# A vision tower on one core: images 0 to 7 take the last tree pass apart, and the closing copies, tables and banks are reordered

### What is the reference?

```python
h = tokens(x)                                     # (16, 256, 192)
h = h + attention(layernorm(h))                   # causal, 12 heads of 16
all_logits = einsum('bsd,nd->bsn', layernorm(h), weights_in)          # 21 nodes
# from the root: new_idx = clip(2 * idx + 1 + (logit > 0), 0, 20), ten steps
act = gelu(logits of the visited nodes, approximate=False)
coeff = einsum('dbs,dbsn->bsn', act, onehot(node_idx))
h = h + einsum('bsn,nd->bsd', coeff, weights_out)
```

### What does the change do?

- GpSimd scales the logits of A before it waits for those of B, in two instructions; ScalarE runs Gelu on A and B apart. The waits of the later Gelu and coefficient steps count accordingly.
- VectorE takes 1/std ahead of copy_logits(5), and the coefficients of A right after `over_sums`, ahead of the last `heads_by_row`.
- GpSimd computes the remainders of A ahead of the walk over B, and `low_parts` of A behind it.
- The X2T copy of image 15 moves from ScalarE to VectorE.
- ScalarE loads Gelu's table by a small activation ahead of logits_t(7), and takes the COT copies 0 and 1 between the split steps of B.
- VectorE adds output group 0 ahead of the coefficients of C.
- TensorE puts coefficients_t(0) ahead of logits(7), and coefficients_t(1) ahead of logits_back(7); output products use six banks in turn instead of four.

```diff
--- before.py
+++ after.py
@@ -226,7 +226,7 @@
         O_BANK = [4, 5]
         MA, MB = 6, 7
         W_BANK = [O_BANK[0], O_BANK[0], MA]
-        OUT_BANK = [2, 3, 4, 6]
+        OUT_BANK = [2, 3, 4, 6, 5, 7]
         ROWS_A, ROWS_B, ROWS_AB, ROWS_C = slice(0, NA), slice(NA, NB), slice(0, NB), slice(NB, NT)
         ADDED = ("dve", "pool", "dve", "pool", "dve", "pool", "dve", "dve")
         PAIRS = B // 2
@@ -247,7 +247,11 @@
 
         def copied(i):
 
-            return (x2d_ok, i - 9) if 10 <= i < 14 else (x2t_ok, i + 1 if i < 10 else i - 3)
+            if i < 10:
+                return (x2t_ok, i + 1)
+            if i == 14:
+                return (x2t_ok, 11)
+            return (x2d_ok, i - 9 if i < 14 else 5)
 
         def evicted(j):
 
@@ -427,22 +431,32 @@
                 causal(Image(0, B - 1), g, 0)
                 causal(Image(0, B - 1), g, 1)
 
+            def scaled(rows):
+
+                n = rows.stop - rows.start
+                pool.tensor_tensor(SL[:, rows, :], LG[:, rows, 0:NODES],
+                                   RSTD[:, rows].rearrange("p (t a) -> p t a", a=1).broadcast_to([P, n, NODES]), ALU.mult).then_inc(sl_ok, 1)
+
             pool.wait_ge(rstd_ok, 4)
             pool.wait_ge(lga_ok, 4)
+            scaled(ROWS_A)
             pool.wait_ge(lgd_ok, 2)
-            pool.tensor_tensor(SL[:, ROWS_AB, :], LG[:, ROWS_AB, 0:NODES],
-                               RSTD[:, ROWS_AB].rearrange("p (t a) -> p t a", a=1).broadcast_to([P, NB, NODES]), ALU.mult).then_inc(sl_ok, 1)
+            scaled(ROWS_B)
             normalise(Image(0, B - 1))
 
-            def low_parts(u, rows):
+            def remainders(u, rows):
 
                 pool.wait_ge(ch_ok, u)
                 pool.tensor_tensor(CR[:, rows, :], CO[:, rows, 0:NODES], C6[:, rows, 0:NODES], ALU.subtract).then_inc(cr_ok, 1)
+
+            def low_parts(u, rows):
+
                 pool.wait_ge(cm_ok, u)
                 pool.tensor_tensor(C6[:, rows, 5 * NODES:], CR[:, rows, :], C6[:, rows, 3 * NODES:4 * NODES], ALU.subtract).then_inc(c6_ok, 1)
 
             pool.tensor_scalar(GN[:, ROWS_B, :, 0], LG[:, ROWS_B, 0:NODES], 0.0, None, ALU.is_le).then_inc(gn_ok, 1)
             pool.tensor_scalar(GN[:, ROWS_B, :, 1], LG[:, ROWS_B, 0:NODES], 0.0, None, ALU.is_gt).then_inc(gn_ok, 1)
+            remainders(1, ROWS_A)
             pool.wait_ge(gn_ok, 2)
             for i, (lo, hi) in enumerate(((0, 1), (1, 3), (3, 7), (7, 10))):
                 after(pool, pw_ok, i)
@@ -450,6 +464,7 @@
                                    RE[:, ROWS_B, lo:hi].rearrange("p t (n c) -> p t n c", c=1).broadcast_to([P, NB - NA, hi - lo, 2]),
                                    GN[:, ROWS_B, lo:hi, :], ALU.mult).then_inc(pw_ok, 1)
             low_parts(1, ROWS_A)
+            remainders(2, ROWS_B)
             low_parts(2, ROWS_B)
 
             n = 0
@@ -689,7 +704,7 @@
                 step(Image(0, n), n % 2)
             last = Image(0, B - 1)
             def gelu(u, rows):
-                act.wait_ge(*((sl_ok, 1) if u == 1 else (slc_ok, 1)))
+                act.wait_ge(*((sl_ok, u) if u < 3 else (slc_ok, 1)))
                 nc.scalar.activation(GE[:, rows, :], SL[:, rows, :], ACT.Gelu).then_inc(ge_ok, 1)
 
             def high_parts(rows):
@@ -721,7 +736,7 @@
                     act.wait_ge(o_ps, j + 1)
                     n = 2 * sum(a == "pool" for a in ADDED[:k])
                     after(act, op_ok, n + j % 2 - 1)
-                    nc.scalar.copy(OC[:, j % 2, :], BANK[OUT_BANK[j % 4]][:, 0:2 * D]).then_inc(oc_ok, 1)
+                    nc.scalar.copy(OC[:, j % 2, :], BANK[OUT_BANK[j % 6]][:, 0:2 * D]).then_inc(oc_ok, 1)
 
             tokens_t(8)
             tokens_t(9)
@@ -732,20 +747,21 @@
                 exp(last, 1, v)
             deviations(4, ROWS_AB)
             logits_t(5)
-            gelu(1, ROWS_AB)
+            gelu(1, ROWS_A)
             tokens_t(14)
+            gelu(2, ROWS_B)
             logits_t(6)
             nc.scalar.activation(WARM[:, 0:1], WARM[:, 1:2], ACT.Sqrt)
             high_parts(ROWS_A)
-            tokens_t(15)
+            middle_parts(ROWS_A)
             deviations(5, ROWS_C)
-            middle_parts(ROWS_A)
+            nc.scalar.activation(WARM[:, 0:1], WARM[:, 1:2], ACT.Gelu)
             logits_t(7)
+            coefficients_t(0)
             high_parts(ROWS_B)
+            coefficients_t(1)
+            middle_parts(ROWS_B)
             gelu(3, ROWS_C)
-            middle_parts(ROWS_B)
-            coefficients_t(0)
-            coefficients_t(1)
             coefficients_t(2)
             output(1)
             coefficients_t(3)
@@ -1077,7 +1093,7 @@
                 for j in range(2 * k, 2 * k + 2):
                     dve.wait_ge(o_ps, j + 1)
                     h = HT[:, 2 * j:2 * j + 2, :].rearrange("p t d -> p (t d)")
-                    nc.vector.tensor_tensor(h, BANK[OUT_BANK[j % 4]][:, 0:2 * D], h, ALU.add).then_inc(od_ok, 1)
+                    nc.vector.tensor_tensor(h, BANK[OUT_BANK[j % 6]][:, 0:2 * D], h, ALU.add).then_inc(od_ok, 1)
 
             dve.wait_ge(mv2_ok, 2 * 12)
             variances(ROWS_AB)
@@ -1092,31 +1108,33 @@
             tokens_t(12)
             tokens_t(13)
             residual(before)
+            own_rstd(4, ROWS_AB)
             copy_logits(5)
-            own_rstd(4, ROWS_AB)
             heads_by_token(last, False)
             heads_by_token(last, True)
             over_sums(last)
+            coefficients(1, ROWS_A)
+            heads_by_row(last)
             residual_statistics(before)
-            heads_by_row(last)
-            coefficients(1, ROWS_A)
             residual(last)
             residual_statistics(last)
             dve.wait_ge(mv2_ok, 2 * B)
             variances(ROWS_C)
+            tokens_t(15)
             copy_logits(6)
             dve.wait_ge(pw_ok, 4)
             last_reach(ROWS_B)
-            coefficients(1, ROWS_B)
+            coefficients(2, ROWS_B)
             own_rstd(5, ROWS_C)
             copy_logits(7)
             dve.wait_ge(lgd_ok, 4)
             scaled(ROWS_C)
             signs(ROWS_C)
             walk(ROWS_C)
-            coefficients(2, ROWS_C)
+            output(0)
+            coefficients(3, ROWS_C)
             for k in range(NQ):
-                if ADDED[k] == "dve":
+                if ADDED[k] == "dve" and k:
                     output(k)
 
         @block.tensor
@@ -1576,17 +1594,15 @@
             project(last)
             logits_back(6)
             tokens_t(15)
-            logits(7)
-            logits_back(7)
 
             def coefficients_t(k):
                 if QD * k < NB:
                     pe.wait_ge(c6_ok, 1 if QD * k < NA else 2)
                 else:
                     pe.wait_ge(co_ok, 3)
-                if k == 0:
-                    pe.wait_ge(*copied(B - 1))
-                elif k >= 2:
+                if k < 2:
+                    pe.wait_ge(*copied(B - 2 + k))
+                else:
                     pe.wait_ge(cot_ok, k - 1)
                 for j in range(QD):
                     if QD * k < NB:
@@ -1603,22 +1619,28 @@
                         pe.wait_ge(ot_ok, 2 * B - 1)
                     elif j == 3:
                         pe.wait_ge(h2_ok, B)
-                    elif j >= 4:
-                        pe.wait_ge(*evicted(j - 4))
+                    elif j in (4, 5):
+                        pe.wait_ge(lgd_ok, j - 1)
+                    elif j >= 6:
+                        pe.wait_ge(*evicted(j - 6))
                     for t in range(2):
                         if QD * k < NB:
-                            ins = nc.tensor.matmul(BANK[OUT_BANK[j % 4]][:, t * D:(t + 1) * D],
+                            ins = nc.tensor.matmul(BANK[OUT_BANK[j % 6]][:, t * D:(t + 1) * D],
                                                    COT[k % 2][:, (2 * i + t) * P:(2 * i + t + 1) * P], W6[:, :], start=True, stop=True)
                         else:
-                            ins = nc.tensor.matmul(BANK[OUT_BANK[j % 4]][:, t * D:(t + 1) * D],
+                            ins = nc.tensor.matmul(BANK[OUT_BANK[j % 6]][:, t * D:(t + 1) * D],
                                                    CF[k % 2][:, (2 * i + t) * P:(2 * i + t + 1) * P], WEX[0:NODES, :], start=True, stop=True)
                     ins.then_inc(o_ps, 1)
 
+            coefficients_t(0)
+            logits(7)
+            coefficients_t(1)
+            logits_back(7)
             pe.wait_ge(w6_ok, 4 + PARTS)
-            for k in range(NQ):
+            output(0)
+            for k in range(2, NQ):
                 coefficients_t(k)
-                if k:
-                    output(k - 1)
+                output(k - 1)
             output(NQ - 1)
 
 
```

### Where does the old version spend its time?

One profiled execution on the slowest core, in us unless ns is written; L12 is line 12 of the kernel. 1 busy time (PEld: TensorE's weight loads), 2 busy tenths in 40 slices (PEclk: granted clock), 3 DMA queues, 4 the chain that ended last, 5 costly groups with the idle time before them and its releaser, 6 DMA issues.

```text
span 364.9 us, 8188 instructions
## 1 busy us (share of the span) xinstructions
PE 299.1 (82%) x2684; PEld 222.0 (61%) x2684; DVE 230.2 (63%) x1135; ACT 191.4 (52%) x394; POOL 189.5 (52%) x410
## 2 busy tenths in 40 slices
PE   0943159798859499999999999999999979799563
PEld 0931118756648366777767777676677657576363
DVE  3100014235557747898889888898888886557872
ACT  1410004334553555865676587567657655548681
POOL 4777710000010237766866686686668665346642
PEclk9995559999987879999999999999999999689967
DMA  8711100120065062353554457353435622000018
GB/s 197 206 22 19 20 9 7 23 55 0 31 124 107 1 121 59 88 125 85 80 110 100 82 87 124 88 86 103 105 74 88 128 87 51 2 2 2 3 56 288
DMA packets 27633, 27.80 MB, mean 76 GB/s; under 512 B 6850, under 2 KB 27328, under 8 KB 27592
## 3 DMA queue, kind: packets, MB, share of 16 engines
q1 hardware_dynamic: 24472, 25.00, 31.4%
q0 software_dynamic: 1184, 1.58, 1.9%
q10 hardware_dynamic: 1936, 0.72, 0.8%
HBM read 4.86 MB, written 3.15 MB: 22 GB/s over the span
## 4 chain that ended last, share of the span: by engine, by line
PE 74%; issue 8%; DVE 6%; ACT 4%; DMA 3%; SPq 3%; POOL 1%; DVEq 0%; ACTq 0%; POOLq 0%
PE bank L1129 8%; PE bank L1306 7%; PE bank L1360 6%; PE bank L1338 6%; PE bank L1251 4%; PE bank L1302 4%; PE bank L1270 3%; PE bank L1342 3%; PE bank L1285 3%; PE bank L1287 3%; PE bank L1259 3%; PE bank L1363 3%; PE bank L1230 2%; PE bank L1242 2%; SPq L303 2%
## 5 line engine op out<-in xcount | busy, mean ns | idle before, releaser
L849 DVE CUSTOM_DVE_ANT_0 C<-bank,MASKV 128x256 bf16<-128x256 f32 (+1 forms) x384 | 112.6, 351 | 31.1 <-PE bank L1306 24.6
L569 ACT ACTIVATE PT<-bank 128x512 f32<-128x512 f32 x144 | 80.7, 606 | 54.1 <-PE bank L1338 50.0
L376 POOL TENSOR_SCALAR_AFFINE_SELECT PT<-PT 128x256 f32<-128x256 f32 x144 | 66.2, 472 | 0.0
L354 POOL TENSOR_TENSOR PART<-RES,PART 128x256 bf16<-128x256 f32 (+1 forms) x31 | 28.0, 902 | 59.9 <-ACT PART L563 59.9
L1129 PE MATMUL bank<-X,OH 128*128 128x192 f32 x128 | 28.5, 366 | 23.2 <-issue 14.4
L372 POOL TENSOR_TENSOR CARRY<-CARRY 1x1 f32<-1x1 f32 x96 | 17.6, 183 | 55.4 <-ACT PT L569 55.4
L1129 PEld LDWEIGHTS bank<-X,OH 128*128 128x128 f32 x128 | 24.1, 214 | 26.2 <-issue 17.7
L767 DVE TENSOR_SCALAR OH<-IR,IOTA 128x1024 f32<-128x1024 int32 x8 | 5.8, 753 | 51.1 <-remote 37.9
L349 POOL DMA_INDIRECT G<-x,I x32 | 31.0, 969 | 9.8 <-issue 9.8
L849 DVE DVE_READ_ACCUMULATOR2_ANT MX<- 128x1 f32 x384 | 31.8, 83 | 0.0
L1360 PE MATMUL bank<-PT,VA 128*32 128x256 f32 x384 | 31.0, 393 | 0.1
(11 more groups left out here) (167 smaller groups left out, 642.9 us busy)
## 6 DMA issues: line engine op xcount, KB each, us to landing
QS<-PART SPq DMA_DIRECT2D x72, 96.0 KB, 3.8
KS<-PART SPq DMA_DIRECT2D x72, 96.0 KB, 3.7
out<-HT SPq DMA_DIRECT2D x7, 384.0 KB, 3.5
KSL<-PART SPq DMA_DIRECT2D x24, 96.0 KB, 3.3
QSL<-PART SPq DMA_DIRECT2D x24, 96.0 KB, 3.5
X<-x SPq DMA_DIRECT2D x8, 96.0 KB
G<-x,I POOLq DMA_INDIRECT x34
IR<-ix1r SPq DMA_DIRECT2D x1, 512.0 KB
```

The lines of the kernel that those rows point to most:

```text
L376: pool.affine_select(out=e, in_=e, compare_op=ALU.is_ge, fill=0.0, base=0, pattern=[[0, n], [1, P]], channel_multiplier=-1).then_inc(cut_o ...
L569: nc.scalar.activation(PT[:, v, :], BANK[T_BANK[(SU * par + v) % 2]][:, :], ACT.Exp, scale=SCALE).then_inc(exp_ok, 1)
L849: ins = nc.vector.tensor_tensor_reduce(JUNK[:, n:n + keys], bank[:, j * keys:(j + 1) * keys], MASKV[:, S - keys:S], 1.0, LOWEST, ALU.add, ...
```

### How long did it take before?

| | before |
|---|---|
| time, median of 3 runs | 368.69 us (367.8 to 370.02) |
| the profiled execution's own time | 366.89 us |
| its span | 364.9 us |
| mean granted TensorE clock | 0.909 |
| PE busy | 299.1 us (82%) |
| DVE busy | 230.2 us (63%) |
| ACT busy | 191.4 us (52%) |
| POOL busy | 189.5 us (52%) |
| written to HBM | 3.15 MB |

### Did it help?

The edit cost 0.73% of the run time.

The kernel after took 369.53 us, median of 20 executions (366.74 to 372.11); the kernel before, beside it, 368.40 us, median of 20 (363.14 to 371.93). The ratio is 1.0073, interval 1.0039 to 1.0107: slower by 0.7%. It leaves out executions more than 1.5% above the fastest of their own kernel, which takes more from the wider scatter of before; the means of all 20 are 369.43 and 368.09 us, 1.3 us or 0.4% apart, known to about 1.2 us, and that is the better figure for the size.

A forecast was written before the change was run, and what follows sets the result against it. The tail was taken as bound by a dependency chain, then the store at 320 GB/s; closing the gap between groups 0 and 1 from 2.3 to 1.4 us takes off about 0.9 us, giving 367.7 us, range 366.1 to 369.2.

The forecast's parts named there:

- a gain of about 0.9 us in the store: Output store: the gap between issues of groups 0 and 1 closes from 2.3 to 1.4 us, shortening the end.
- the stretch ahead of the change stays as it is, and the tail decides: Everything before 336 us unchanged; the tail is bound first by a dependency chain, then by the store.
- the store is full at 320 GB/s and its end is set by when the groups arrive: Final store from 356 us: 3.15 MB need 9.8 us; groups 0 and 1 reaching SyncE set the end.
- group 1 would come 1 us sooner and close the gap behind group 0: ScalarE, rid of a copy and a table load, feeds GpSimd sooner; group 1 ends near 353.4 instead of 354.43 us.
- the walk of C would end 1.2 us later and group 0 0.1 us sooner: Last logits copied near 348.2 instead of 347.07 us; walk ends near 350.9, VectorE's group 0 add at about 352.0.
- group 2 "follows at 354.5": Output group 2 follows group 1, which GpSimd ends near 353.4 us, at 354.5 us.
- the fp32 products would start 0.7 us sooner and be hidden: TensorE's last products, from 356.41 us for 2.86 us before, begin some 0.7 us sooner; the store hides this.
- the six banks remove no wait that ends last: TensorE's output products: six banks in turn instead of four take away no wait that ends last.

### Why was the prediction wrong?

The forecast was 367.7 us, range 366.1 to 369.2, with a gain of about 0.9 us in the store; measured were 369.53 us, ratio 1.0073, means 1.3 us apart. Times "of the tail" below count from one instruction that all kernels share, the start of VectorE's transposition of the last image's heads (338.91 us before, 340.20 us after), to the end of the span. C stands for the tiles of images 12 to 15, a group for four tiles of output, of which VectorE adds groups 0, 2, 4, 6 and 7 and GpSimd the others.

- **That the stretch ahead of the change stays as it is, and the tail decides:** right for the program, but its scatter is larger than the effect. The instruction that the tails are counted from started anywhere from 333.8 to 341.5 us in eleven profiled executions whose program up to there is the same but for its last few instructions. The difference of the means, 1.3 us and once more 1.45 us, agrees with the tails, 26.0 against 27.5 us, less the 0.27 us that the change saves just ahead of them.
- **That the store is full at 320 GB/s and its end is set by when the groups arrive:** right. It held in the kernel after as well.
- **That group 1 would come 1 us sooner and close the gap behind group 0:** right. GpSimd ended group 1 at 14.7 us of the tail instead of 15.5, and the store's idle 1.1 us behind group 0 were gone.
- **That the walk of C would end 1.2 us later and group 0 0.1 us sooner:** the walk was 1.8 us later, and group 0's store was issued 0.5 us later. Two things were mis-sized. The transposition of the last head rows, put behind the coefficients of images 0 to 7, began 0.7 us later and not 0.3. And the forecast had the projection at the speed of before: TensorE idled 2.15 us ahead of it instead of 1.75, the granted clock fell to 0.50, and it took 2.50 instead of 1.56 us. With twelve small transposes put on TensorE ahead of it the projection took 1.56 us and the walk ended 1.3 us later than before, so the clock is about 0.5 us of the delay. When the same kernel was traced again the clock fell later, the projection took 1.72 us, but the logits of images 14 and 15 then took 1.08 instead of 0.65 us, and the walk was 1.6 us later.
- **That group 2 "follows at 354.5":** this is the step that failed. Behind an add of group 0 that ends at 352.0 us, it leaves the coefficients of C the 1.4 us they took before. They stand between group 0 and group 2 on VectorE. The change put them behind a later walk (1.8 us) and behind the add of group 0 (1.0 us), and so into the time in which GpSimd adds group 1, which itself had been made earlier. There they took 3.1 instead of 1.4 us. Together 4.5 us: they ended at 16.8 instead of 12.3 us of the tail, and group 2 was added at 17.7 us of the tail, not near 15.6. With GpSimd's adds made to wait for them, and nothing else changed, they took 1.1 us with multiplications of 0.24 and 0.33 us.
- **That the fp32 products would start 0.7 us sooner and be hidden:** they started 1.5 us later and took 5.48 instead of 2.86 us, at granted clock 0.50 after 2.1 us of idleness. Hidden they were not quite: in the last 2 us the store ran dry, for about 0.6 us. With twelve small transposes put on TensorE into that wait they took 2.86 us, but the bulk of the traffic still ended at 26.8 us (26.7 after), by the late group 2.
- **That the six banks remove no wait that ends last:** not tested by itself. No wait on a bank stands in the chain of the kernel after.

**The main cause** of the longer tail is the late group 2: the coefficients of C, late and stretched by GpSimd's adds, hold VectorE, and the store stands nearly idle (0.34 and 0.14 of the DMA engines in two windows of 1 us) between groups 1 and 2, for 1.4 us in all. That more than takes back the 1.1 us won behind group 0. The slow last products add 0.6 us, and the later walk lets the store start 0.5 us later: together 1.4 of the 1.5 us. Two runs show it in their traces. With group 2 added ahead of the coefficients, on top of the twelve transposes on TensorE, the traffic ended at 25.7 instead of 26.8 us. With the coefficients of C given back their place at three points (last head rows ahead of the coefficients of images 0 to 7, logits of images 14 and 15 ahead of the transposes of coefficients, coefficients of C ahead of group 0) it ran without a gap and ended at 25.6 instead of 26.7 us and the tail was 26.4 instead of 27.5 us, with all the other parts of the change still in. With the first two of the three only it ended at 27.1. In device time the kernel with all three stood at 0.9991 (0.9930 to 1.0052) of before, its mean 0.6 us above; the spread of the executions does not let times alone tell it from the kernel after or from before, so that the cause is shown for the tail of the traced executions, and for the 0.4% in device time only as far as the tails stand for it. Four other variants (the last head rows first, the coefficients of C ahead of group 0, TensorE filled ahead of them or ahead of the projection), whose traced tails are 1.7 to 3.2 us longer than before's, measured no slower than before.

The Trainium skill, "SBUF — State Buffer", section "Who interferes with whom", says that a VectorE instruction with two SBUF inputs contends with a GpSimd instruction that reads SBUF, that the port pair is an exclusive lock, and that a `tensor_reduce` never contends on trn2. By that rule the trace agrees: the multiplications with both inputs in SBUF went from 0.24 and 0.33 to 1.05 and 1.00 us, each about as long as one GpSimd add (1.0 us), while the reduction took 0.23 us and VectorE's adds with one input in PSUM stayed at 0.56 us in the same stretch.

The Trainium skill, "TensorE: Matmul & The Clock Gate", section "What's actually happening", gives an idle array 1.2 GHz. Here 2.1 us of idleness were followed by a granted clock of 0.50, and with twelve transposes ahead of the same wait, which left 1.2 us of it idle, it stayed at 1.00 through the last products.

### What carries over to other kernels?

Before a step is put ahead of a chain on an in-order engine, lay that chain out again to its end with every engine that will be busy beside it: an instruction keeps its old duration only if its neighbours keep their times. When a store is full at the end, look for the group that will be missing in the middle, not for the first one; here a gap of 1.4 us there was paid in full, while products that took 2.6 us longer cost at most 0.6 us. And when executions scatter by more than the effect, count the tails from an instruction that both kernels share.

### What did the hardware show that was not expected?

- A small VectorE multiplication of 128x88 elements took 0.24 us alone and 1.05 us beside GpSimd's adds of 128x384 fp32, and the next one, of 128x160, 1.00 instead of 0.33 us: the delay comes once for each instruction, inside its recorded time. One of 128x80 ahead of them, which began in the moment when GpSimd went from its first add to its second, kept its 0.23 us in the kernel after, and took 0.94 us when the same kernel was traced again. In the kernel before the same instruction of 128x80 had met a GpSimd step of 0.49 us and taken 0.51 us, which is why the coefficients of C took 1.4 us there and 1.1 us when nothing ran beside them. GpSimd's four adds took 4.04 us beside them and 3.85 us without.
- The granted clock did not fall in the idle stretch of 355 to 357 us but about 0.5 us after work had begun again, and stayed at 0.50 through 7 us of nearly full work. In kernels with the same program the first fall came at different times: during the projection in one execution, behind it in another.
- The same program up to the last attention steps reached a given instruction between 333.8 and 341.5 us. The tails of the same eleven executions lay between 26.0 and 29.2 us, so of the 5 to 10 us between the fastest and the slowest execution of one kernel the larger part seems to arise ahead of the tail. Its cause was not looked into.
